# When the last scan is over: fewer tiles of the last image but one beside the last attention, the rest beside the last scatters

### What does this kernel compute?

```python
x = x + _L0_conv_ref(_gn(x), ...)          # state-space layer, with the scan
t = _to_tokens(x)
t = t + _L1_attn_ref(_ln_t(t), ...)        # softmax(q) over channels, softmax(k) over tokens
t = t + _L1_ffn_ref(_ln_t(t), ...)         # top 2 of 8 experts

def _L1_ffn_ref(x, Wg, W1, W2, W3, b3):
    logits = jnp.einsum('bsd,de->bse', x, Wg)
    top_logits, top_idx = jax.lax.top_k(logits, TOP_K)
    ...
    act = jax.nn.silu(h) * g               # h = x W1, g = x W3 + b3, for each expert
    out = jnp.einsum('bse,bsef,efd->bsd', C, act, W2)
```

### What does the change do?

The function `experts` asks a new function, `pace`, at which t image 6 stands at step n of the last pass. Up to step 146 (`SPREAD`, the first scatter) t goes evenly from 259 to 329, that is by 70 in 112 steps; from there to step 184 evenly from 329 to 417; it stands still to step 190 (`RESUMED`, before 184), and goes on by one a step. `SOONEST` goes from 276 to 264, so that image 7's experts come twelve steps later, and the pass is twelve steps longer (`T_END`). Each tile loads its weights as before, and no buffer or instruction is added. By the lists of steps, 13 tiles have their first step ahead of the first scatter's, 30 from there on.

```diff
-T_HOLD, SOONEST = T_GATHER[0] - 1, 276
-ENDED, RESUMED = 34, T_SCATTER_LAST[-1] + 2
+T_HOLD, SOONEST = T_GATHER[0] - 1, 264
+ENDED, SPREAD, RESUMED = 34, T_SCATTER_LAST[0], T_SCATTER_LAST[-1] + 8
+SLOWLY = 70
 T_END = T_SUM[-1] + STORE + 1 + SC - SOONEST
@@
     def experts(self, k):
 
         if self.ended:
-            own = [min(T_HOLD, T_W + 3 * (n - ENDED) // 2) + max(0, n - RESUMED) for n in (k, k + 1)]
+            own = [self.pace(n) for n in (k, k + 1)]
             return ((self.q, k + 2 * SC), *((self.p, t) for t in range(*own) if k >= ENDED), (self.j, k - SC + SOONEST))
         return (self.q, k + 2 * SC), (self.p, k + SC)
+
+    def pace(self, k):
+
+        if k < SPREAD:
+            return T_W + SLOWLY * (k - ENDED) // (SPREAD - ENDED)
+        first = T_W + SLOWLY
+        return min(T_HOLD, first + (T_HOLD - first) * (k - SPREAD) // (RESUMED - 6 - SPREAD)) + max(0, k - RESUMED)
```

### What does the profiler show before the change?

How to read it: one execution, slowest core, us unless ns; L and a number is a source line. 1 busy time by engine, 2 the same in 40 slices (tenths; PEclk the granted TensorE clock), 3 DMA queues, 4 the chain that set the end, 5 groups by cost and what they waited for, 6 DMA issues and landing times.

```text
span 3930.2 us, 68984 instructions
## 1 busy us (share of the span) xinstructions
PE 3143.1 (80%) x17390; PEld 2004.2 (51%) x17390; DVE 2983.5 (76%) x5234; ACT 2550.2 (65%) x6158; POOL 2907.8 (74%) x3055
## 2 busy tenths in 40 slices
PE   5687888778889887989889887988889888777282
PEld 3233354335556555655556555655556455567272
DVE  3698989988898888878887888878888789722110
ACT  3355677557867776676867776676767676667151
POOL 1465767686769886888868886888868887966655
PEclk9788899789989999999999998999989898989686
DMA  3965656465869586886878687886879587867473
GB/s 88 212 146 136 152 128 161 120 161 139 219 180 261 148 220 182 235 209 177 220 191 237 152 219 184 229 214 170 222 193 253 143 220 181 242 189 233 122 231 110
DMA packets 420323, 730.02 MB, mean 186 GB/s; under 512 B 56203, under 2 KB 313814, under 8 KB 417750
## 3 DMA queue, kind: packets, MB, share of 16 engines
q1 hardware_dynamic: 302422, 484.13, 49.8%
q10 hardware_dynamic: 99072, 203.47, 17.0%
q0 software_dynamic: 18432, 37.93, 3.6%
HBM read 596.93 MB, written 100.07 MB: 177 GB/s over the span
## 4 chain that ended last, share of the span: by engine, by line
POOL 24%; PE 21%; issue 21%; DVE 15%; ACT 11%; DMA 4%; ACTq 2%; SPq 1%; POOLq 1%; DVEq 0%; PEldq 0%
POOL prod L690 10%; DVE state L1574 6%; PE ps_conv L893 5%; PE ps_main L959 4%; POOL rows_in L790 4%; DVE ps_x L1561 3%; POOL hidden L802 3%; DMA dt_rep<-dt_dram 3%; POOL got L813 3%; PE ps_g L1077 2%; ACT dt_rep L1198 2%; PE ps_g L1084 2%; PE ps_y L973 2%; PE ps_h L1065 2%; ACT big_u L1330 1%
## 5 line engine op out<-in xcount | busy, mean ns | idle before, releaser
L690 POOL TENSOR_TENSOR prod<-state,c_rep 128x384 f32<-128x384 f32 x1536 | 1532.6, 1007 | 607.2 <-DVE state L1574 589.3
L1574 DVE TENSOR_TENSOR_SCAN state<-dt_rep,carry,ps_x 128x384 f32<-128x384 f32 x1280 | 1284.6, 1004 | 0.0
L1561 DVE TENSOR_TENSOR ps_x<-ps_x,db_rep 128x384 f32<-128x384 f32 x1536 | 852.1, 555 | 247.3 <-PE ps_x L907 231.6
L1198 ACT ACTIVATE dt_rep<-dt_rep,vecs 128x384 f32<-128x384 f32 x1536 | 918.0, 615 | 148.6 <-DMA dt_rep<-dt_dram 88.5
L907 PE MATMUL ps_x<-x_stack,copy 96*128 96x384 bf16 x1536 | 534.9, 350 | 313.9 <-DVE state L1574 311.9
L893 PE MATMUL ps_conv<-gx,w_conv 128*128 128x384 f32 x1728 | 688.6, 506 | 7.8 <-DVE parts L1591 4.6
L907 PEld LDWEIGHTS ps_x<-x_stack,copy 96*128 96x128 bf16 x1536 | 153.7, 100 | 682.8 <-DVE state L1574 496.2
L1382 ACT ACTIVATE g_sb<-ps_g,w_down 128x128 f32<-128x128 f32 x1032 | 304.1, 371 | 226.6 <-PE ps_g L1084 223.2
L1791 DVE SCALAR_TENSOR_TENSOR silu<-silu,ps_h 128x384 f32<-128x384 f32 x344 | 185.8, 540 | 327.6 <-ACT silu L1373 326.7
L802 POOL TENSOR_TENSOR hidden<-g_sb,silu 128x384 f32<-128x384 f32 x344 | 343.8, 999 | 97.8 <-ACT u_out L1388 84.2
L1065 PE MATMUL ps_h<-u_t,w_up 128*128 128x128 f32 x2064 | 325.1, 297 | 113.4 <-DVE silu L1791 91.6
(11 more groups left out here) (256 smaller groups left out, 4952.8 us busy)
## 6 DMA issues: line engine op xcount, KB each, us to landing
dt_rep<-dt_dram SPq DMA_DIRECT2D x384, 768.0 KB
w_up<-in_w_exp ACTq DMA_DIRECT2D x344, 384.0 KB
w_down<-in_w_exp ACTq DMA_DIRECT2D x344, 193.5 KB
x_stack<-parts SPq DMA_DIRECT2D x576, 48.0 KB
u_in<-rows_in SPq DMA_DIRECT2D x344, 64.5 KB
rows_out<-u_out SPq DMA_DIRECT2D x344, 64.0 KB
dt_dram<-dt SPq DMA_DIRECT2D x192, 96.0 KB
qv<-in_x SPq DMA_DIRECT2D x48, 192.0 KB
```

Of the source, the lines that this page charges most:

```text
L690: pool.tensor_tensor(prod[:, k % HS, :], state[:, k % HS, :], c_rep[:, c % 2, :], ALU.mult).then_inc(s_prod.sem, 1)
L1198: act.activation(dt_rep[:, g % XS, q, :], dt_rep[:, g % XS, q, :], ACT.Exp, scale=decay_rate).then_inc(s_decay.sem, 1)
L1561: dve.tensor_tensor(x_n, x_n, db_rep[:, c % 2, :], ALU.mult).then_inc(s_inflow.sem, 1)
L1574: dve.tensor_tensor_scan(state[:, k % HS, :], dt_rep[:, g % XS, q, :], ps_x[k % XB][:, 0:T], init, ALU.mult, ALU.add).then_inc(s_state.sem, 1)
```

### How fast was the old version?

| | us |
|---|---|
| median of 3 runs (3925.7 to 3926.9) | 3926.63 |
| the profiled execution, time | 3932.03 |
| the profiled execution, span from first to last instruction | 3930.2 |
| PE, VectorE, ScalarE, POOL busy in the span | 3143.1, 2983.5, 2550.2, 2907.8 |
| last pass: load of image 7's rows after its scan, at | 3463.2 |
| first scatter of image 7, at | 3657.2 |
| last scatter of image 7, over at | 3706.8 |
| first gather of image 7, at | 3865.7 |

### Faster or slower?

The edit hardly moved the run time (-0.43%).

The changed kernel takes 3908.07 us in the median (3903.09 to 3910.54), the kernel before beside it 3926.39: a ratio of 0.9957, with a 95% interval of 0.9946 to 0.9968. In a second set it was 3904.72 against 3924.41, 0.9954 (0.9938 to 0.9970). It is faster by 0.4 to 0.5%, some 18 to 20 us; the forecast was 3917, 10 us faster. The direction and the range held; the gain that was forecast is a little over half of the one that came.

The account below looks back on a forecast made before the run. The prediction took the ring of tiles, not a full engine, to bound the attention; last scatter 14.0 us earlier, plus 4 in the tiles stage, made -10 from the median 3926.6: 3917 us, range 3903 to 3936.

Parts of the forecast that it names:

- attention stage: Load of image 7's rows to first scatter, 194.1 us before: gains 66 less 8, first scatter at 3599 instead of 3657.2.
- sections: Attention cut at q's maximum subtraction, row statistics, second statistics, second half of logits, first scatter: gains 8, 5, 12, 34, 7.
- The last pair: Second statistics to second half of the logits, then to the first scatter: gains 34 and 7 us.
- clock term: In the attention, PE at 1.2 GHz after four long waits (q's maximum, both statistics, sort): 8 us lost, bounds 0 and 25.
- pace among the scatters: Scatter stage: 2.96 us a tile beside one indirect transfer, 29 steps, 85.8 us; stage 93.6 instead of 49.6.
- landing of the first 18: Scatter stage: POOL's wait for the first 18 scatters to land, 2 us, 4 at most; 1.7 charged in the sum.
- ring: Chain of waits of tiles through PE, ScalarE and VectorE with one bank; bounds the scatter stage at 2.96 us a tile.
- tiles stage: After the last scatter, image 7's 43 tiles and image 6's gathers, 158.9 us before: plus 4, bounds 0 and 8.
- queue of gathers: Tiles stage: ten gathers and three additions ahead of image 7's first multiply, 6 us later; 2 to 3 given back.
- transfers rival: Transfers bound the scatter stage; at 3.69 us a tile it costs 21 us, giving 3938; chance 0.11.
- Cold attention: Rival: all attention products at 1.2 GHz, 25 us instead of 8, giving 3934, no measurable change; chance 0.18.
- deeper gain: Rival: PE keeps its clock, scatter stage at POOL's pace, 84 instead of 93.6, giving 3899; chance 0.18.

Follow-up runs that it names:

- the doses: The changed kernel with 0 or 22 instead of 13 tiles of image 6 ahead of the first scatter: 3939.52 us and 3901.27 us.
- light_weights: The changed kernel loading only 128 of 768 and 128 of 387 weight columns for image 6's tiles in the last pass: 3905.08 us, ratio 0.9945.
- dose_none: The changed kernel with no tile of image 6 ahead of the first scatter, all 43 starting with it: 3939.52 us, ratio 1.0028.
- warm: The changed kernel with 54 unneeded identity matmuls ahead of PE's long waits in the last attention: 3907.16 us, ratio 0.9950.

### Why the prediction came out as it did

**What bounds the attention stage** was read rightly: the tiles, not an engine that is full. By sections, the forecast gains were 8, 5, 12 and 34 with 7; the profile has 9.1, 3.9, 12.9 and 35.4. That moving tiles shortens the stage was right; one price for each tile would not have been, as the doses show. The last pair contains the clock: 41 were forecast without it, 35.4 and, in the other profile, 39.0 came.

**The clock term was mis-sized.** 66 of gains less 8 for the clock made 58; 61.3 and 66.3 came. The charge that the sum bears out is 0 to 5, if the gains were right. The first three sections, which hold two of the four places it was taken for, came out at 25.9 with 25 forecast, so none of it shows there; behind them 3.7 us lie between two profiles of one kernel, 2.8 of them in PE's products at the lower clock.

**The pace among the scatters was mis-sized**, and this is the step that failed most clearly: 2.96 a tile, taken from the stretch with gathers, was 2.85. The stage was forecast at 93.6 and took 88.3. With 29 steps the pace makes 3.2 of the difference; nearly all the rest is the landing of the first 18, charged at 1.7 on top, which lies inside the 82.54 us: POOL needs 2.2 us for a multiply and a scatter, PE 2.83 for a tile, and so POOL catches up what it waits. That the ring bounds and neither POOL nor transfers do was right, as the chain of waits shows for POOL and light_weights for transfers. The row of tiles alone, 2.88, would have been nearer.

**The tiles stage**, 4 forecast and 4.3 measured (3.7 in the second profile), was right in size, and that was in part luck. Its working named the queue of gathers, 6 less 2 for what comes back later, and called the late weights hidden by the 15.5 us of gathers. They are not hidden, as they delay the rows; the queue alone gave 2.4 and the weights alone 3.0 in single profiles, and the shares stay open. The first multiply was forecast at 15.5 after the last scatter and came at 17.5: eleven gathers and four additions stand ahead of it, where ten and three were counted, and the first of them waited 1.10 us for a store, for which nothing was charged.

**The rivals.** The transfers rival fell with light_weights. Cold attention was there in kind, spells at 1.2 GHz on the path, but not at 25 us. The time of 3908 lies just outside the forecast's own 3909 to 3926, inside the deeper gain's 3899 to 3909, near its end; of that rival's two conditions, no clock charge and a scatter stage at POOL's pace of 84, the first is half true and the second is not: POOL had room. So the range held, and neither path came as it was told. In sum, -10 was forecast, -18.4 is in the profile: of the 8.4 between them, 3.3 come from the attention and the clock and 5.3 from the scatter stage, less 0.3 in the tiles stage.

### What carries over to other kernels?

The price of a filler task is not one number: here the first 13 tiles cost 0.4 to 0.8 us each, as they go into waits, and the last 21 cost 2.3. So the question for such a move is what the next task costs on either side, and the place to look for is where both prices are equal. When work moves into an idle stretch, ask what that stretch was silently doing: here it loaded the next tiles' weights. And a high DMA share is no proof of a bound: at 0.86 it cost this ring nothing, while 1.7 MB at the wrong moment delayed the rows by 3 to 5 us.

### What did the runs show that was not expected?

POOL stops for 2 to 4 us ahead of one scatter of image 7, and it is the same one in all kernels but dose_none: the 29th of 36, with 3.53 us in the change, 2.18 in the kernel before, where no tile runs beside it, and 4.28 in warm; in dose_none the gap at that scatter is 0.42. The change has no part in it: in the kernel before, the 29th scatter of every image but image 1 comes 2.2 to 4.1 us late (in image 1 it is the 21st, 2.40), and in dose_none that of image 6 does too, 3.74. The profile names no releaser that fits. Its cause is open, and no kernel here was made to find it.

Two profiles of one kernel can differ by 5 us in the attention stage alone (132.8 and 127.8), of which 3.7 lie in the stretch where the granted clock differed, and the tiles stage took 160.1 in light_weights and 163.2 in the change with the same order of work. A change of less than that in such a stage is not to be read from one profile.
